# The first norm folded into the projection, routing by eight-largest and index search, and the next batch's projections moved ahead of the second norm

## The chip, the cores and the metric

The kernel runs on one core of one Trainium2 chip. The metric is the time of one execution on the device in microseconds (us). The core has five engines with a queue each: TensorE (PE, matrix products and transposes), VectorE (DVE), ScalarE (ACT), GpSimd (POOL) and SyncE (SP, which only starts transfers). They meet through semaphores: an instruction waits until a count is reached, and adds to a count when it is done.

## The reference

The kernel computes a graph attention layer and a mixture of experts, each behind a norm without learned factors and each with its residual, on 32 graphs of 256 nodes with 128 features:

```python
def _layernorm(x, axis=-1, eps=1e-05):
    return (x - mean(x)) / sqrt(var(x) + eps)

# graph attention, on xn = _layernorm(x)
h = einsum('bnd,od->bno', xn, W)
e = (h @ a_left)[:, :, None] + (h @ a_right)[:, None, :]
e = where(e > 0, e, 0.2 * e)
e = where(adj == 0, -1e9, e)
x = x + einsum('bij,bjd->bid', softmax(e, axis=-1), h)

# mixture of experts, on xf = _layernorm(x), 8 experts of width 512
top_w, top_i = top_k(xf @ Wg + bg, 2)
w = softmax(top_w)
for e in range(8):
    out += w_dense[:, e:e + 1] * (gelu(xf @ W1[e] + b1[e]) @ W2[e] + b2[e])
x = x + out
```

## The kernel before

The program has three stages. The **graph stage** goes over eight batches of four graphs (1024 nodes, 8 tiles of 128). For a batch it normalises, projects, builds the scores, takes the softmax and adds the residual; then it normalises again, computes eight logits for each node, picks the two largest, ranks the nodes of each expert, and packs each node's row (two float16 halves and its number). GpSimd then scatters the rows to the region of their expert in memory: 16 indirect transfers for a batch, eight for the first choices and eight for the second, each with 128 rows. The **expert stage** loads 71 tiles of 256 rows, runs the expert's two layers on them and scatters the results back. The **last stage** reads each node's two results, weighs and adds them.

Each engine's program is written out by hand, and nothing reorders it. A function `batch(i, j, l, ...)` exists on PE, ACT and DVE. It works on three batches at once: the scores of batch `i`, the residual and the second norm's statistics of `j = i - 1`, and the routing of `l = i - 2`. In what follows a "round" is one call of `batch` with all three; there are rounds i = 2 to 7, and a last call with `i` None. A round on DVE runs in this order: `residual` of the first two graphs of j, `mask` (the adjacency turned into 0 or -1e30), `right_scores` (adds the right score and takes the row maximum), routing, `residual` of the other two, `right_scores` of the other two, `destinations`, `row_maxima`, `rows` (which completes the pack of l and lets POOL begin), `statistics` of j, `leaky` (the leaky rectifier, four operations), `factors` (a chain of small operations for 1/sqrt(var + eps)) and `second_norm`.

The parts that the change and the prediction touch:

- `normalise` (ACT, L412): xn = x times rstd plus shift for batch i + 1, eight tiles. `turn_first` and `project` on PE take their input from it; `project` also makes the right scores with one product against `wr_rep`, and signals `s_hr`, for which `right_scores` (DVE, L833) waits.
- `copy_h` (ACT, L427): the projected rows from PSUM into `h_sb`, one instruction of 258 columns for a graph.
- `second_norm`: in the rounds shown the first four tiles are made by DVE (L862) and the last four by ACT (L455). `turn_second(j, 0)` on PE waits for the first four (`s_xn2[0]`), `turn_second(l, 1)` for the last four; `route` computes the logits from both.
- routing on DVE (`first_choice`, `second_choice`, `choose`, L872 to L894): maximum, comparison, product with a ramp, maximum, comparison, twice over; `picks` is the sum of both choices. `rank` on PE waits for it.
- `scatter` (POOL, L369) and `low_weights` (POOL, L378: the low halves of one expert's weights, two subtractions). The scatter of batch b waits for `s_pack`; two pack buffers alternate, and the expert stage starts only when all 128 scatters have landed.

All these are plain queues: a function that waits on PE holds everything written behind it.

## Time and profile before

| | |
|---|---|
| median of 3 runs | 540.44 us (539.71 to 540.45) |
| the profiled execution's own time | 540.64 us |
| its span, first to last instruction | 538.9 us |
| busy in the span: DVE, PE, POOL, ACT | 436.1, 334.7, 317.3, 312.4 us |
| instructions | 12316 |

The busy figures are sums over three stages with different limits, so none of them names the bound. In the profile a row of a timeline gives the start and the length of a group of instructions, and in brackets the idle time ahead of it with what ended it.

### The profile page before, as it was taken

To read this page: it belongs to the slowest core of one execution; us is meant where nothing else is said; L and a number is where in the kernel's file an instruction comes from. 1 tells how busy PE (TensorE), PEld (TensorE's weight loads), DVE (VectorE), ACT (ScalarE), POOL (GpSimd) and SP (SyncE) were. 2 spreads that over 40 slices of the span, in tenths; PEclk is the share of its full clock that TensorE was granted. 3 is DMA by queue.
4 is the path that set the end of the run, shared out by engine and by line. 5 is a ranking of instruction groups with operands and counts; after the bars stand their busy time and mean duration, and the time that the engine had idled before them with its cause. 6 is when DMAs were issued, how large, how long until landed. Compare 5 with 4: busy or idle time off the path is not lost.

```text
span 538.9 us, 12316 instructions
## 1 busy us (share of the span) xinstructions
PE 334.7 (62%) x3465; PEld 306.5 (57%) x3465; DVE 436.1 (81%) x1304; ACT 312.4 (58%) x713; POOL 317.3 (59%) x302
## 2 busy tenths in 40 slices
PE   1646839393939485230029999999999999910000
PEld 1535739392938474230018999999999999910000
DVE  5988999989998889868009999998999999910897
ACT  3478888788888958311017767776776777600000
POOL 2000128787878788886723777777777777774000
PEclk9768797788879787755559999999999999975555
DMA  8963041424223111111425655554454443112996
GB/s 264 320 154 119 0 123 42 157 58 143 89 75 114 50 44 47 44 44 49 127 50 72 109 100 106 109 105 98 94 92 96 95 84 75 51 42 78 334 345 181
DMA packets 115313, 58.98 MB, mean 109 GB/s; under 512 B 63995, under 2 KB 108960, under 8 KB 115252
## 3 DMA queue, kind: packets, MB, share of 16 engines
q1 hardware_dynamic: 97872, 36.63, 28.8%
q0 software_dynamic: 8640, 16.87, 10.5%
q10 hardware_dynamic: 8740, 4.72, 2.9%
q8 instruction: 32, 0.52, 0.4%
q14 instruction: 29, 0.24, 0.2%
HBM read 25.85 MB, written 23.94 MB: 92 GB/s over the span
## 4 chain that ended last, share of the span: by engine, by line
POOL 51%; issue 29%; DVE 5%; DMA 5%; SPq 3%; PE 2%; ACT 2%; DVEq 1%; POOLq 1%; ACTq 0%
POOL expert_rows L369 25%; POOL expert_out L392 22%; DVE X L1116 4%; DMA X<-in_x_dram 3%; SPq L290 2%; POOL w1l L378 2%; POOL w2l L378 2%; DMA wf<-expert_out 1%; DVEq L1116 1%; POOLq L392 1%; PE bank L619 1%; ACT xn L412 1%; PE bank L628 1%; SPq L286 1%; SPq L284 1%
## 5 line engine op out<-in xcount | busy, mean ns | idle before, releaser
L392 POOL DMA_INDIRECT expert_out<-y_sb,tag x142 | 158.0, 1113 | 60.9 <-issue 42.7
L562 ACT ACTIVATE S<-bank,b1T,inv 128x256 f32<-128x256 f32 x284 | 137.4, 564 | 82.4 <-PE bank L723 82.2
L737 PE MATMUL bank<-w2h,adj_sb 128*128 x568 | 100.2, 219 | 1.3 <-DVE hl L1087 1.2
L738 PE MATMUL bank<-w2l,adj_sb 128*128 x568 | 99.8, 219 | 0.0
L739 PE MATMUL bank<-w2h,hl 128*128 x568 | 99.8, 219 | 0.0
L721 PE MATMUL bank<-xT,w1h 128*128 128x256 f16 x284 | 78.4, 276 | 31.9 <-DMA xT<-expert_rows 31.9
L1087 DVE SCALAR_TENSOR_TENSOR hl<-S,scale,adj_sb 128x1024 f16<-128x1024 f32 x71 | 91.2, 1284 | 2.5
L1085 DVE TENSOR_SCALAR adj_sb<-S,scale 128x1024 f16<-128x1024 f32 x71 | 61.9, 872 | 35.2 <-ACT S L562 32.5
L369 POOL DMA_INDIRECT expert_rows<-pack_even,target_even x64 | 68.7, 1074 | 36.3 <-issue 18.3
L369 POOL DMA_INDIRECT expert_rows<-pack_odd,target_odd x64 | 68.4, 1069 | 23.0 <-issue 20.0
L723 PE MATMUL bank<-xT,w1l 128*128 128x256 f16 x284 | 78.3, 276 | 0.0
L722 PE MATMUL bank<-xT,w1h 128*128 128x256 f16 x284 | 78.3, 276 | 0.0
L619 PE MATMUL bank<-ident,S 128*128 128x128 f32 x128 | 28.8, 378 | 58.2 <-ACT S L441 58.2
L737 PEld LDWEIGHTS bank<-w2h,adj_sb 128*128 128x128 f16 x568 | 55.5, 98 | 3.6 <-issue 2.6
L619 PEld LDWEIGHTS bank<-ident,S 128*128 128x128 f32 x128 | 21.4, 196 | 62.5 <-ACT S L441 62.5
L1116 DVE SCALAR_TENSOR_TENSOR X<-wf,wts,X 128x128 f32 x128 | 35.3, 347 | 26.1 <-DMA wf<-expert_out 23.1
L738 PEld LDWEIGHTS bank<-w2l,adj_sb 128*128 128x128 f16 x568 | 55.5, 98 | 1.5 <-issue 0.2
L739 PEld LDWEIGHTS bank<-w2h,hl 128*128 128x128 f16 x568 | 55.5, 98 | 0.0
L721 PEld LDWEIGHTS bank<-xT,w1h 128*128 x284 | 28.1, 99 | 34.7 <-issue 32.0
L628 PE MATMUL bank<-h_sb,pT 128*128 128x128 f32 x256 | 46.1, 347 | 0.6 <-DVE rmax L833 0.6
L628 PEld LDWEIGHTS bank<-h_sb,pT 128*128 128x128 f32 x256 | 42.8, 257 | 1.8 <-issue 1.0
L1096 DVE SCALAR_TENSOR_TENSOR y_sb<-bank,inv,b_rep 128x256 f32<-128x256 f32 x71 | 33.9, 478 | 1.8 <-PE bank L739 1.2
(147 smaller groups left out, 678.0 us busy)
## 6 DMA issues: line engine op xcount, KB each, us to landing
adj_sb<-in_adj_dram SPq DMA_DIRECT2D x8, 1024.0 KB
wf<-expert_out SPq DMA_DIRECT2D x32, 256.0 KB, 5.8
X<-in_x_dram SPq DMA_DIRECT2D x8, 512.0 KB, 7.8
out_dram<-X ACTq DMA_DIRECT2D x16, 256.0 KB, 5.8
expert_out<-y_sb,tag POOLq DMA_INDIRECT x142
wf<-in_L_ffn_W_dram SPq DMA_DIRECT2D x1, 2048.0 KB, 12.8
xT<-expert_rows SPq DMA_TRANSPOSE x71
tag<-expert_rows SPq DMA_DIRECT2D x71, 1.0 KB
```

What stands on the lines that cost most here:

```text
L369: pool.indirect_dma_start(rows_d[:, :], bass.IndirectOffsetOnAxis(ap=targets[b % 2][:, c, t:t + 1], axis=0), packs[b % 2][:, c, t, :], Non ...
L392: pool.indirect_dma_start(y_d[:, :], bass.IndirectOffsetOnAxis(ap=tag[:, s % TS, half, :].bitcast(U32), axis=0), y_sb[:, s % YR, half * P: ...
L562: ins = act.activation(hid[:, k, c * T:(c + 1) * T], Z[k][c // 2][:, (c % 2) * T:(c % 2 + 1) * T], ACT.Gelu, bias=b1T[:, bass.ds(e * C + c ...
L628: last = pe.matmul(AR[g % 2][:, t * P:(t + 1) * P], pT[:, g, n * N + t * P:n * N + (t + 1) * P], h_sb[:, g, n, 0:D], start=(n == 0), stop= ...
L721: pe.matmul(z, hi, xT[:, s % XS, 0:T], start=True, stop=False)
L722: pe.matmul(z, hi, xT[:, s % XS, T:2 * T], start=False, stop=False)
L723: last = pe.matmul(z, lo, xT[:, s % XS, 0:T], start=False, stop=True)
L737: pe.matmul(y, hh[:, u % 4, at], hi, start=(c == 0), stop=False)
L738: pe.matmul(y, hh[:, u % 4, at], lo, start=False, stop=False)
L739: last = pe.matmul(y, hl[:, u % 4, at], hi, start=False, stop=(c == C - 1))
L1087: dve.scalar_tensor_tensor(hl[:, k, :], hid[:, s % 2, :], scale[:, 2:3], hh[:, k, :], ALU.mult, ALU.subtract).then_inc(s_split, 1)
L1116: last = dve.scalar_tensor_tensor(xt, yf[:, k, c, t, :], wts[:, c, bass.ds(q * FT + t, 1)], xt, ALU.mult, ALU.add)
```

## The change

1. **First norm folded into the projection.** The projection's weights are centred once (each row less its mean), so that the mean of x drops out of the product; `turn_first` takes X itself, and `copy_h` multiplies by rstd as it copies, now one instruction of 130 columns for each tile (two for a graph). `normalise`, `xn` and the first norm's shift are gone. The right scores are column 130 of the projected rows; a new PE function `right` spreads them with two products against the identity.
2. **Routing.** `choices` takes the eight largest logits of each tile, sorted (`max`), and their places (`max_index`), one instruction each for a tile as the code is written, and makes both choices' masks with one comparison. The eight statistics of the batch after next stand in its gaps, all behind the wait for the logits; four stood ahead of it.
3. **Order.** `project(i + 1, 0)` and `project(i + 1, 1)` with their copies stand at the end of the round, ahead of `turn_second(j, 0)` on PE and of `second_norm(j)` on ACT. In every round with an `i`, all eight tiles of the second norm are made by ACT; in the last call both engines make four.
4. **Start-up.** Transfers are in another order, so that x of batch 2 and the adjacency of batch 1 come ahead of W2. The two searches for the weights' largest value move: W1's behind `row_maxima(0)` and W2's into the second call; `scales` moves into the second call too, and each expert's weights are split a round later. `low_weights(b)` now stands between the two halves of each batch's scatter, for b = 0 to 7; it was once ahead of all and then seven times between.

The diff, cut to its core:

```diff
+            sp.dma_start(wg[:, :], Wg).then_inc(s_wl, 16)
             load_x(1)
             sp.dma_start(w1f[:, :].rearrange("p (e h) -> p e h", e=E), W1.rearrange("e d h -> d e h")
                          ).then_inc(s_w1, 16)
+            load_x(2)
+            sp.wait_ge(s_mask, G)
+            load_adj(1)
+            load_x(3)
             sp.dma_start(w2f[:, :].rearrange("p (k d) -> p k d", d=D), W2.rearrange("e (c p) d -> p (e c) d", p=P)
                          ).then_inc(s_w2, 16)
-
...
+            for b in range(2, NB):
                 sp.wait_ge(s_mask, b * G)
                 load_adj(b)
...
+                if b + 2 < NB:
+                    load_x(b + 2)
...
-            low_weights(0)
             for b in range(NB):
                 scatter(b, 0, s_pack)
-                if b + 1 < NB:
-                    low_weights(b + 1)
+                low_weights(b)
                 scatter(b, 1, s_pack2)
...
             def copy_h(i, g):
-                act.wait_ge(s_hr, i * G + (g + 1))
-                act.activation(h_sb[:, g, :, :], HB[g % 2][:, 0:GT * (D + 1)].rearrange("p (t d) -> p t d", t=GT),
-                               ACT.Copy).then_inc(s_h, 1)
+                act.wait_ge(s_hm, i * G + (g + 1))
+                act.wait_ge(s_rstd, i + 1)
+                for t in range(GT):
+                    n = g * GT + t
+                    last = act.activation(h_sb[:, g, t, :], HB[g % 2][:, t * (D + 2):(t + 1) * (D + 2)], ACT.Copy,
+                                          scale=rstd[:, i % 2 * 2, n:n + 1])
+                last.then_inc(s_h, 1)
...
+            def second_norm(j, shared):
                 act.wait_ge(s_rstd2, j + 1)
                 act.sem_inc(s_aturn, 1)
-                for t in range(2 * GT, BT):
-                    last = act.activation(xn2[:, t, :], X[:, bass.ds(j * BT + t, 1), :], ACT.Identity,
-                                          bias=shift[:, 1, t:t + 1], scale=rstd[:, 1, t:t + 1])
-                last.then_inc(s_xn2[1], 1)
+                for t in range(2 * GT if shared else 0, BT):
+                    last = act.activation(xn2[:, t, :], X[:, j * BT + t, :], ACT.Identity,
+                                          bias=shift[:, t:t + 1], scale=rstd[:, 1, t:t + 1])
+                    if t == 2 * GT - 1 or t == BT - 1:
+                        last.then_inc(s_xn2[t // (2 * GT)], 1)
...
                     add_left(i)
-                    if l is not None:
-                        second_pack(l)
+                if l is not None:
+                    second_pack(l)
+                if i is not None:
                     for g in range(G):
                         probs(i, g)
                         if g >= 1:
                             turned_probs(i, g - 1)
                     turned_probs(i, 3)
-                if l is not None and i is None:
-                    second_pack(l)
+                if i is not None and i + 1 < NB:
+                    copy_h(i + 1, 0)
+                    copy_h(i + 1, 1)
                 if j is not None:
-                    if more:
-                        second_norm(j)
+                    second_norm(j, shared=i is None)
                     turned_second(j, 0)
                     if i is None:
                         turned_second(j, 1)
 
...
+            def right(i, g):
+                pe.wait_ge(s_h, i * G + (g + 1))
+                if i:
                     pe.wait_ge(s_x1, (i - 1) * G + (g + 1))
-                pe.matmul(AR[g % 2][:, N:2 * N], wr_rep[:, :], xnT[:, g, :], start=True, stop=True
-                          ).then_inc(s_hr, 1)
+                elif g >= 2:
+                    pe.wait_ge(s_s, g - 1)
+                for t in range(GT):
+                    last = pe.matmul(AR[g % 2][:, N + t * P:N + (t + 1) * P],
+                                     h_sb[:, g, t, D + 1:D + 2].broadcast_to([P, P]), ident[:, :],
+                                     start=True, stop=True)
+                last.then_inc(s_hr, 1)
...
-            def batch(i, j, l, more):
-
-
-                if i is not None:
-                    project(i, 0, j is None)
-                    project(i, 1, j is None)
+            def batch(i, j, l):
+                if i is not None:
+                    right(i, 0)
+                    right(i, 1)
...
-                    project(i, 2, j is None)
+                    project(i, 2)
                 if l is not None:
                     rank(l)
                 if i is not None:
-                    project(i, 3, j is None)
-                if more:
+                    project(i, 3)
+                if i is not None and i + 1 < NB:
                     turn_first(i + 1, 1)
                 if i is not None:
+                    right(i, 2)
+                    right(i, 3)
                     turn_probs(i, 0)
                     turn_probs(i, 1)
                     for g in range(2):
                         attend(i, g, i * G + (g + 3))
                         turn_probs(i, g + 2)
+                if i is not None and i + 1 < NB:
+                    project(i + 1, 0)
+                    project(i + 1, 1)
                 if j is not None:
                     turn_second(j, 0, i is not None)
...
-            def second_norm(j, shared):
-
-                for t in range(2 * GT if shared else BT):
-                    last = dve.tensor_scalar(xn2[:, t, :], X[:, bass.ds(j * BT + t, 1), :], mv[:, 1, t, 0:1],
+            def second_norm(j):
+                for t in range(2 * GT):
+                    last = dve.tensor_scalar(xn2[:, t, :], X[:, j * BT + t, :], mv[:, 1, t, 0:1],
                                              rstd[:, 1, t:t + 1], ALU.subtract, ALU.mult)
-                    if t == 2 * GT - 1 or t == BT - 1:
-                        last.then_inc(s_xn2[t // (2 * GT)], 1)
-
...
+            def choices(l, b):
                 if b is not None:
...
-                    for t in range(4):
-                        dve.bn_stats(stats[:, 0, t, :], X[:, bass.ds(b * BT + t, 1), :])
                 dve.wait_ge(s_lg, l + 1)
...
+                rout.beside(dve.tensor_tensor(lg[:, :, :], LOGITS.rearrange("p (t e) -> p t e", e=E),
+                                              bg_rep[:, :].rearrange("p (o e) -> p o e", o=1).broadcast_to([P, BT, E]),
+                                              ALU.add), b, (0, 1))
+                for t in range(BT):
+                    last = dve.max(top[:, t, :], lg[:, t, :])
+                rout.beside(last, b, (2, 3))
+                for t in range(BT):
+                    last = dve.max_index(top_at[:, t, :], top[:, t, :], lg[:, t, :])
+                rout.beside(last, b, (4, 5))
+                rout.beside(dve.tensor_tensor(
+                    oh[:, :, :, :],
+                    ramp[:, :].rearrange("p (c t e) -> p c t e", c=1, t=1).broadcast_to([P, 2, BT, E]),
+                    top_at[:, :, 0:2].rearrange("p t (c o) -> p c t o", o=1).broadcast_to([P, 2, BT, E]),
+                    ALU.is_equal), b, (6, 7))
+                dve.tensor_tensor(picks[:, :, :], oh[:, 0, :, :], oh[:, 1, :, :], ALU.add).then_inc(s_picks, 1)
+                dve.tensor_tensor(gap[:, l * BT:(l + 1) * BT], top[:, :, 1], top[:, :, 0], ALU.subtract)
...
+                if i == 0:
+                    dve.wait_ge(s_x[1], 16)
+                    factors(2, False, statistics(2, 1))
+                    maximum(0, w1f, s_w1)
+                    dve.wait_ge(s_prep, 1)
+                    link(dve.tensor_reduce(wmax[:, 2:3], b1T[:, 0:E * C], AX, ALU.max, apply_absolute_value=True), s_v)
+                    dve.tensor_copy(wmax[:, 3:4], wmax[:, 2:3])
+                if i == 1:
+                    maximum(1, w2f, s_w2).then_inc(s_amax, 1)
...
+                if i == 1:
                     scales()
...
+                if i is None:
+                    second_norm(j)
```

Around the end of a round the program of PE reads as follows before the change. `S` is turned into `pT` by the rows with `ident,S`; the rows with `xn` are the second norm's tiles (buffer numbers are left out), those with `wT` are `project` and those with `wr_rep` the right scores:

```order
L619 MATMUL bank<-ident,S 128x128 x4
L637 MATMUL bank<-ident,xn 128x128 x4
L603 MATMUL bank<-wT,xnT 128x129 x2
L610 MATMUL bank<-xnT,wr_rep 128x256
L603 MATMUL bank<-wT,xnT 128x129 x2
L610 MATMUL bank<-xnT,wr_rep 128x256
L637 MATMUL bank<-ident,xn 128x128 x4
L644 MATMUL bank<-wg,xn2T 128x8 x8
```

And after it, where the rows with `ident,h_sb` are `right`:

```order
L601 MATMUL bank<-ident,S 128x128 x4
L579 MATMUL bank<-wT,xT_g 128x130 x4
L619 MATMUL bank<-ident,xn 128x128 x4
L590 MATMUL bank<-ident,h_sb 128x128 x4
L619 MATMUL bank<-ident,xn 128x128 x4
L626 MATMUL bank<-wg,xn2T 128x8 x8
```

Before, the first half of the second norm's tiles (`turn_second(j, 0)`) is followed by projections and right scores, two graphs' worth. After, the projections stand ahead of `turn_second(j, 0)`, and `right`, which alone gives `s_hr` now, stands behind it.

The same place on ACT before the change, from the last two copies of `pT` on, where `xn` by L455 is the second norm and by L412 the first:

```order
L423 ACTIVATE pT<-bank 128x512 x2
L455 ACTIVATE xn<-X,shift,rstd 128x128 x4
L447 ACTIVATE xn2T<-bank 128x512
L427 ACTIVATE h_sb<-bank 128x258 x2
L447 ACTIVATE xn2T<-bank 128x512
L412 ACTIVATE xn<-X,shift,rstd 128x128 x8
```

And after it, where `xn` by L443 is the second norm, eight tiles:

```order
L408 ACTIVATE pT<-bank 128x512 x2
L415 ACTIVATE h_sb<-bank,rstd 128x130 x4
L443 ACTIVATE xn<-X,shift,rstd 128x128 x8
L436 ACTIVATE xn2T<-bank 128x512 x2
L465 ACTIVATE w1h<-wf,scale 128x512
```

The four copies of `h_sb` moved ahead of the second norm, the second norm has eight tiles on ACT where it had four, and the eight operations of the first norm are gone from behind it.

## Rows read from the trace of the kernel before

**Rows 1.** Stretch of 30 us: engines' busy time (and instructions), granted clock, DMA.

```profile
110.00:140.00 30.00, 20.46 (x147) 18.80 (x146) 27.12 (x124) 24.93 (x64) 23.14 (x22) 0.84 0.31 95
```

**Rows 2.** Page, part 4: the chain that ended last, by line.

```profile
POOL expert_rows L369 25%; POOL expert_out L392 22%; DVE X L1116 4%; DMA X<-in_x_dram 3%; SPq L290 2%; POOL w1l L378 2%; POOL w2l L378 2%; DMA wf<-expert_out 1%; DVEq L1116 1%; POOLq L392 1%; PE bank L619 1%; ACT xn L412 1%; PE bank L628 1%
```

**Rows 3.** Timeline of POOL, one round (start us, length us, what, idle before).

```profile
129.25 0.96 POOL L369 DMA_INDIRECT expert_rows<-pack_even,target_even  x1 [1.48 <-DVE target_even L920]
130.52 3.23 POOL L369 DMA_INDIRECT expert_rows<-pack_even,target_even  x1 [0.30 <-issue]
...
143.80 0.98 POOL L369 DMA_INDIRECT expert_rows<-pack_even,target_even  x1 [0.17 <-issue]
...
152.68 0.95 POOL L369 DMA_INDIRECT expert_rows<-pack_even,target_even  x1 [0.31 <-issue]
```

**Rows 4.** Timeline of DVE, one round.

```profile
104.49 2.48 DVE L849 SCALAR_TENSOR_TENSOR S<-S 128x512 f32<-128x512 f32 x4
...
111.08 1.11 DVE L862 TENSOR_SCALAR xn<-X,mv,rstd 128x128 f32<-128x128 f32 x4 [0.25 <-DVE shift L814]
...
115.11 0.42 DVE L833 CUSTOM_DVE_ANT_0 S<-S,bank 128x256 f32<-128x256 f32 x1 [0.45 <-PE bank L610]
...
119.12 0.20 DVE L885 TENSOR_TENSOR lg<-bank,bg_rep 128x64 f32<-128x64 f32 x1
...
122.45 0.23 DVE L893 TENSOR_TENSOR picks<-oh 128x64 bf16<-128x64 f32 x1
...
130.44 2.48 DVE L849 SCALAR_TENSOR_TENSOR S<-S 128x512 f32<-128x512 f32 x4
```

**Rows 5.** Timeline of POOL, its last three batches.

```profile
205.41 0.95 POOL L369 DMA_INDIRECT expert_rows<-pack_odd,target_odd  x1 [0.31 <-issue]
...
229.40 0.96 POOL L369 DMA_INDIRECT expert_rows<-pack_even,target_even  x1 [0.30 <-issue]
...
251.96 0.96 POOL L369 DMA_INDIRECT expert_rows<-pack_odd,target_odd  x1 [0.30 <-issue]
...
272.46 0.95 POOL L369 DMA_INDIRECT expert_rows<-pack_odd,target_odd  x1 [0.30 <-issue]
```

**Rows 6.** Timeline of ACT, end of a round and start of the next.

```profile
113.64 0.60 ACT L423 ACTIVATE pT<-bank 128x512 f32<-128x512 f32 x1 [1.22 <-PE bank L619]
114.13 1.64 ACT L455 ACTIVATE xn<-X,shift,rstd 128x128 f32<-128x128 f32 x4
...
116.15 0.65 ACT L427 ACTIVATE h_sb<-bank 128x258 f32<-128x258 f32 x2
...
117.16 3.19 ACT L412 ACTIVATE xn<-X,shift,rstd 128x128 f32<-128x128 f32 x8
```

**Rows 7.** Timeline of PE, around the same time.

```profile
113.44 0.60 PE L637 MATMUL bank<-ident,xn 128*128 128x128 f32 x4
113.87 0.61 PE L603 MATMUL bank<-wT,xnT 128*128 128x129 f32 x4
...
116.32 2.08 PE L644 MATMUL bank<-wg,xn2T 128*128 128x8 f32 x16
```

**Rows 8.** Groups of DVE by line and form: busy us, mean ns of one, idle before.

```profile
L800 DVE BATCH_NORM_AGGREGATE mv<-stats 128x2 f32<-128x6 f32 x128 | 9.7, 153 | 0.4 <-DVE stats L791 0.2
L924 DVE TENSOR_REDUCE wmax<-wf 128x1 f32<-128x4096 f32 x2 | 8.8, 4412 | 0.0
```

**Rows 9.** Timeline of DVE, start-up: statistics, first and second `leaky`, first pack.

```profile
32.02 1.64 DVE L791 BATCH_NORM_STATS2 stats<-X 128x6 f32<-128x128 f32 x8 [1.47 <-DMA X<-in_x_dram]
33.58 2.48 DVE L849 SCALAR_TENSOR_TENSOR S<-S 128x512 f32<-128x512 f32 x4
...
53.00 2.49 DVE L849 SCALAR_TENSOR_TENSOR S<-S 128x512 f32<-128x512 f32 x4
...
76.86 0.17 DVE L920 CAST target_even<-target_f 128x16 uint32<-128x16 f32 x1
```

**Rows 10.** Timeline of DVE: the pack of batch 5 complete.

```profile
204.26 0.17 DVE L920 CAST target_odd<-target_f 128x16 uint32<-128x16 f32 x1
```

313 lines of the change are left out of this document (120 added, 193 removed).

## The prediction

> **What bounds the kernel now.** I read the chain that ended last first, then POOL's timeline, then DVE's, and last those of ACT and PE for one round. In the chain the scatter of expert rows alone holds 25% of the span, some 135 us [rows 2]: the graph stage ends when POOL has issued its 128 scatters. POOL's timeline shows its price: 143.80 to 152.68 is seven scatters, so 1.27 us each, and one scatter a round takes 3.23 us where the others take 0.96, the one at 130.52, over the time of DVE's `leaky` from 130.44 [rows 3, 4]. Eight scatters ahead of the weights and eight behind make 20.3 us; from 229.40 to 251.96 a batch without that stall took 22.56 [rows 5], so the weights' two subtractions add 2.2; with the stall of 2.3 a full batch costs POOL 24.8 us.
>
> DVE is slightly slower: `leaky` starts at 104.49 and again at 130.44, a round of 25.95 us [rows 4], and DVE was busy for 27.12 of 30 us around it [rows 1]. POOL waits 1.48 us for the pack at 129.25, 0.3 of which it spends between any two scatters [rows 3]. Over the last batches POOL is behind and DVE is not waited for: the pack of batch 5 is complete at 204.43 [rows 10], POOL starts on it at 205.41, and works on to the last scatter's end, 272.46 + 0.95 = 273.41 [rows 5]. The profiled execution took 540.64 us, so everything around that, mostly the untouched expert stage, is 267.2 us. (Its own time is 0.2 above the median of the runs shown.) What the reader should carry on: a quicker DVE round gains at most 1.1 us, until POOL's 24.8 binds; a slower one costs in full.
>
> **The round, step by step.** I count from the start L of `leaky`.
>
> *The wait for the right scores.* Before, DVE's `right_scores` begins at 115.11, L + 10.6, after a wait of 0.45 [rows 4]. Its signal hung on PE's first transposes of the second norm at 113.44 [rows 7], whose tiles DVE itself had made from 111.08 on [rows 4]. Now ACT makes them. Its last copy of `pT` starts at 113.64 and its next instruction at 114.13, L + 9.64 [rows 6]. Then come four copies of `h_sb`. An instruction of 130 columns with a scale from memory isn't in the trace: two of 258 columns without one take 0.65 with the overlap, 0.27 each, and a tile of 128 columns with scale and bias from memory 0.39 (eight in 3.19) [rows 6]. So 0.13 (half the columns at one rate) to 0.39; I take 0.26, between them, 1.0 for four. The first four of eight second-norm tiles cost 4 x 0.39 = 1.5. That is L + 12.2. PE then needs 0.43 from its four transposes to the next product and 0.61 for two products of one graph [rows 7], and three handovers of some 0.04 make L + 13.4. That is 2.8 later than before. DVE's own four tiles (1.11 us plus the 0.25 ahead [rows 4]) go, but this gains nothing: DVE only arrives earlier at the same wait, which I expect at some 3.5 us.
>
> *The logits.* ACT finishes all eight tiles at L + 13.75; transposes 0.60 [rows 7], copy 0.60 (as the `pT` copy [rows 6]) and half of the sixteen product rows, 1.1 [rows 7], give L + 16.3 with handovers. DVE needed 4.0 from `right_scores` to the logits (115.11 to 119.12) [rows 4], less the four statistics that moved behind the wait (0.2 each, from eight in 1.64 [rows 9]): L + 16.6 at most. I take L + 16.5.
>
> *Routing.* From logits to `picks` DVE took 3.33 us, and from the logits to the next `leaky` 11.32 [rows 4]. Now this piece holds the sum with the bias and the comparison (0.3 together), all eight statistics (1.6) and 16 instructions that no row shows. Their nearest rows on either side are the statistics' aggregates, 9.7 us for 128, 0.076 each, on six elements [rows 8], and the statistics themselves, 0.205. For eight elements I go nearer the first, 0.13: 2.1 us. Sum 4.1, which is 0.75 more. Behind it, five small operations become three (some 0.4 less), and `right(i, 2)` stands behind `rank`, a projection and four transposes on PE (0.2 of wait). So 11.3 becomes 11.9, and the round 16.5 + 11.9 = 28.4 us.
>
> The Trainium skill (Vector Engine (DVE) Microarchitecture Reference, section 3.9) says that the positions come from a separate `MATCH_VALUE_LOAD` and `FIND_INDEX_8` pass. By it the eight `max_index` would be sixteen instructions, 24 in all: 1.8 us at 0.076 and 3.1 at 0.13, a round of 28.1 to 29.4. No row here shows it.
>
> **The start.** The first `leaky` is at 33.58 and the second at 53.00; the first pack is complete at 77.03 [rows 9]. Up to the first `leaky`, W2's search goes (4.41 [rows 8]), the wait of 1.47 for x goes [rows 9], and DVE's copies of the prepared weights go to ACT (an estimate of 1). Against that, DVE must now wait for the weights' preparation and the first projection, where W1's search and the statistics of batch 1 had filled the time; the bounds are nothing and the 8.8 of both searches [rows 8], and I take 6. So `leaky` comes 1 earlier. In the second call W2's search adds 4.4, `scales` moves in behind `leaky`, and the later right scores add about 1 (the gain from `scales` leaving the first call cancels it nearly): 4.4 in sum. The third call grows like a round, about 2.2. The pack of batch 0 is so complete about 5.5 later, at 82.5.
>
> **The sum.** Packs 1 to 3 follow at 28.4 each; packs 4 and 5 come from rounds without eight statistics (1.6 less, of which 0.3 covered gaps), at 27.1. That is 82.5 + 85.2 + 54.2 = 221.9, 17.5 after the 204.43 of before. Each round is longer than POOL's 24.8, so POOL has no backlog and starts batch 5 at 222.2. From there it is POOL's own: before, 205.41 to 273.41, 68.0 us [rows 5]; now 2.2 more for the weights between the halves of batch 7, and 0.7 more because the whole `leaky` falls on its scatter. Packs 6 and 7 come some 23 and 17 us after each other, under POOL's 24.8; that cover is thin for pack 6 and costs one for one once it is gone. 222.2 + 70.9 = 293.1, and 293.1 + 267.2 = **560.3 us**, 3.7% slower. The transfers' new order costs nothing: the adjacency and x of each later batch are asked for a round ahead. The product with a broadcast column instead of `wr_rep` costs PE the same, and PE waits anyway.
>
> **Rivals.**
> - *Faster.* The removed DVE work counts, because the right scores are there in time; that needs them by L + 9.5, before ACT could have done even its first second-norm tile (L + 9.64). Then POOL paces everything: five batches at 24.8 and 70.9 for three is 194.9 behind the first scatter, and with that at 75 (1 us from the start, 1.4 from the second norm off 77.35) the time is 75 + 194.9 + 267.2 = 537. It turns from a gain to a loss where the first scatter starts after 78.5. DVE's high busy share speaks for it, the order on ACT and PE against it. Chance 0.07.
> - *The eight-largest pair is dear.* 24 instructions at the statistics' 0.205 are 4.9 instead of 2.1, 2.8 on six packs: 577. For: nothing overlaps if each waits for its forerunner's state. Against: all neighbours this small take 0.08. Chance 0.12.
> - *ACT is quicker.* Copies at 0.13 and searches at 0.076 take 0.5 and 0.9 off a round, and less wait at the start 2: 6 x 1.4 + 2 off, 550. Chance 0.13.
> - *No change to measure*: the first rival with its start eaten up. Chance 0.02.
>
> **How the numbers follow.** The forecast as worked out (553 to 569) has 0.66. A measurement of this kernel tells about 0.2% from no change. Faster is the first rival, 0.07; the same 0.02; slower all else, 0.91. The range leaves out the faster rival and most of the dear one: 547 to 574.
>
> **What the profile would show.** Right: DVE idle 3 to 4 us ahead of `right_scores` in every round, released by PE's `right`; `leaky` 28 us apart; POOL idle some 3 us ahead of each batch up to batch 5; one DVE idle before the logits of about 1 us. Wrong: `leaky` under 26 us apart; `right_scores` without a wait; POOL back to back from batch 1 on; instructions of `max` over 0.2 us apart.

## The result, and the profile after

The changed kernel takes **562.7 us** (median of 4 runs, 562.29 to 564.41) against 540.28 (4 runs): ratio 1.042, 95% interval 1.040 to 1.044. Forecast were 560.3 us and a range of 547 to 574. The profiled execution of after took 564.41 us, 23.8 more than the one of before, and the sums below are made against it. The ratios leave out runs in a slow state, over 1.5% above the fastest of their kernel; there is one, of a later experiment (550.2 us).

The chain that ended last, by line, now has entries of the start that before it hadn't: a DMA of `wg` and DVE's search of the weights [rows 2].

```profile
POOL expert_rows L365 24%; POOL expert_out L386 22%; DVE X L1067 4%; POOL w1l L374 2%; DMA wg<-in_L_ffn_Wg_dram 2%; POOL w2l L374 2%; DVE wmax L900 2%; DMA wf<-expert_out 1%; DVEq L1067 1%; PE bank L610 1%; POOLq L386 1%; DVE stats L777 1%;
```

POOL's timeline: first scatter, first subtraction, the first scatters of four batches, and the last scatter.

```profile
87.18 1.31 POOL L365 DMA_INDIRECT expert_rows<-pack_even,target_even  x1 [30.86 <-DVE target_even L896]
...
106.40 1.14 POOL L374 TENSOR_TENSOR w1l<-wf,w1h 128x512 f16<-128x512 f32 x1 [6.97 <-issue]
...
171.93 0.96 POOL L365 DMA_INDIRECT expert_rows<-pack_odd,target_odd  x1 [2.17 <-DVE target_odd L896]
...
198.26 0.96 POOL L365 DMA_INDIRECT expert_rows<-pack_even,target_even  x1 [1.67 <-DVE target_even L896]
...
224.55 0.96 POOL L365 DMA_INDIRECT expert_rows<-pack_odd,target_odd  x1 [1.87 <-DVE target_odd L896]
...
250.28 0.95 POOL L365 DMA_INDIRECT expert_rows<-pack_even,target_even  x1 [1.18 <-DVE target_even L896]
...
295.45 0.96 POOL L365 DMA_INDIRECT expert_rows<-pack_odd,target_odd  x1 [0.30 <-issue]
```

Batch 5 starts at 224.55 where it was 205.41 [rows 5], and the last scatter ends at 296.41, 23.0 later; around it lie 268.0 us (267.2 before). The 23.0 are made up so: the first pack is complete 9.8 later (77.03 [rows 9], now 86.86); from there to the pack of batch 5 it takes 137.4 instead of 127.4, 10.0 more; POOL takes that pack up after 0.3 us instead of 1.0, 0.7 less; and from there to the end it takes 71.9 instead of 68.0, 3.9 more.

One round of DVE, beside [rows 4]:

```profile
116.45 2.48 DVE L836 SCALAR_TENSOR_TENSOR S<-S 128x512 f32<-128x512 f32 x4
...
130.37 0.42 DVE L820 CUSTOM_DVE_ANT_0 S<-S,bank 128x256 f32<-128x256 f32 x1 [3.65 <-PE bank L590]
...
131.74 2.52 DVE L812 TENSOR_SCALAR S<-adj_sb 128x512 f32<-128x512 int32 x2
134.19 0.21 DVE L857 TENSOR_TENSOR lg<-bank,bg_rep 128x64 f32<-128x64 f32 x1
134.32 0.47 DVE L770 BATCH_NORM_STATS2 stats<-X 128x6 f32<-128x128 f32 x2
134.71 0.62 DVE L861 MAX8 top<-lg 128x8 f32<-128x8 f32 x8
...
137.70 0.20 DVE L871 TENSOR_TENSOR picks<-oh 128x64 bf16<-128x64 f32 x1
...
140.80 0.42 DVE L820 CUSTOM_DVE_ANT_0 S<-S,bank 128x256 f32<-128x256 f32 x1 [1.61 <-PE bank L590]
...
146.34 1.27 DVE L836 SCALAR_TENSOR_TENSOR S<-S 128x512 f32<-128x512 f32 x2
```

The wait for PE's `right` is there, 3.65 us. The eight `max` take 0.62 together. The two masks at 131.74 take 2.52 us, where the same two take 0.75 in other rounds, while POOL subtracts weights (131.36 to 133.6). So DVE reaches the logits late, and `picks` too. What PE does meanwhile is in the busy times by stretch (columns: PE, PEld, DVE, ACT, POOL busy, then the granted clock, where 1.00 is 2.4 GHz and 0.50 is 1.2, then DMA):

```profile
134.45:136.45 2.00, 1.37 (x13) 1.17 (x11) 2.00 (x24) 1.05 (x4) 1.39 (x3) 1.00 0.37 87
136.45:138.45 2.00, 0.49 (x11) 0.50 (x12) 2.00 (x15) 1.02 (x2) 1.70 (x2) 1.00 1.04 340
138.45:140.45 2.00, 2.00 (x13) 2.00 (x13) 0.74 (x4) 1.39 (x4) 1.39 (x3) 0.61 1.07 335
140.45:142.45 2.00, 0.91 (x5) 0.61 (x3) 1.65 (x10) 1.05 (x2) 1.61 (x2) 0.50 0.72 223
```

PE stood still for 2.14 us until `picks` came, then its clock fell to 1.2 GHz, and `right` of the last two graphs took 1.91 where it takes 1.16: DVE waited 1.61 for it (0.88 in the next round). The pause alone does not decide: one round earlier PE stood still for 2.41 us at the same place, and the clock stayed. The two rounds:

```profile
108.85 0.20 PE L633 MATMUL bank<-picks,before 128*128 128x64 bf16 x1 [2.41 <-DVE picks L871]
...
110.06 1.16 PE L590 MATMUL bank<-ident,h_sb 128*128 128x128 f32 x8
...
137.96 0.20 PE L633 MATMUL bank<-picks,before 128*128 128x64 bf16 x1 [2.14 <-DVE picks L871]
...
139.44 1.91 PE L590 MATMUL bank<-ident,h_sb 128*128 128x128 f32 x8
```

On ACT, the list that the prediction counted; on PE, behind it, the first transposes of the second norm, `right`, and the second transposes (one round earlier; before, [rows 6, 7]):

```profile
96.99 1.14 ACT L415 ACTIVATE h_sb<-bank,rstd 128x130 f32<-128x130 f32 x4
98.00 3.19 ACT L443 ACTIVATE xn<-X,shift,rstd 128x128 f32<-128x128 f32 x8
```

```profile
99.70 0.66 PE L619 MATMUL bank<-ident,xn 128*128 128x128 f32 x4 [2.35 <-ACT xn L443]
100.20 1.06 PE L590 MATMUL bank<-ident,h_sb 128*128 128x128 f32 x8
101.24 0.66 PE L619 MATMUL bank<-ident,xn 128*128 128x128 f32 x4
```

The start, on DVE, beside [rows 9]:

```profile
7.25 1.65 DVE L777 BATCH_NORM_STATS2 stats<-X 128x6 f32<-128x128 f32 x8 [3.76 <-DMA X<-in_x_dram]
...
18.20 0.42 DVE L820 CUSTOM_DVE_ANT_0 S<-S,bank 128x256 f32<-128x256 f32 x1 [4.10 <-issue]
...
21.73 0.42 DVE L820 CUSTOM_DVE_ANT_0 S<-S,bank 128x256 f32<-128x256 f32 x1 [1.90 <-issue]
...
34.74 2.48 DVE L836 SCALAR_TENSOR_TENSOR S<-S 128x512 f32<-128x512 f32 x4
...
51.38 4.41 DVE L900 TENSOR_REDUCE wmax<-wf 128x1 f32<-128x4096 f32 x1
...
86.69 0.17 DVE L896 CAST target_even<-target_f 128x16 uint32<-128x16 f32 x1
```

By the program the waits of 4.10 and 1.90 us are for PE's `right`. PE itself begins late: it may turn the biases (`b_in`) and go on to x only when the small transfers have landed. The change asks for `wg`, 4 KB, behind the adjacency of 1 MB, and the order before asked for it ahead. First after, then before, where the same transposes follow at 9.10:

```profile
11.98 0.32 PE L681 MATMUL bank<-ident,b_in 34*128 34x34 f32 x1 [6.89 <-DMA wg<-in_L_ffn_Wg_dram]
```

```profile
8.72 0.45 PE L583 MATMUL bank<-ident,w_in 128*128 128x128 f32 x1 [8.72 <-DMA b_in<-in_L_ffn_b_dram]
```

### The profile page after: what moved, and what is told of

Same layout as the page of the kernel before. It is cut to its first block, busy times and chain, and to the rows that moved or that the text cites. A ratio compares the mean times of both kernels' runs of the same rounds, so it can differ in the third digit from the quotient of the medians.

```text
span 562.7 us, 12544 instructions
## 1 busy us (share of the span) xinstructions
PE 338.1 (60%) x3529; PEld 314.1 (56%) x3529; DVE 409.9 (73%) x1351; ACT 309.8 (55%) x719; POOL 319.0 (57%) x301
## 3 DMA queue, kind: packets, MB, share of 16 engines
q1 hardware_dynamic: 97872, 36.63, 27.7%
q10 hardware_dynamic: 8740, 4.72, 2.8%
## 4 chain that ended last, share of the span: by engine, by line
POOL 49%; issue 31%; DVE 8%; DMA 4%; PE 3%; DVEq 1%; POOLq 1%; ACT 1%; SPq 1%; ACTq 0%
POOL expert_rows L365 24%; POOL expert_out L386 22%; DVE X L1067 4%; POOL w1l L374 2%; DMA wg<-in_L_ffn_Wg_dram 2%; POOL w2l L374 2%; DVE wmax L900 2%; DMA wf<-expert_out 1%; DVEq L1067 1%; PE bank L610 1%; POOLq L386 1%; DVE stats L777 1%; DVE S L820 1%; PE bank L571 1%; PE bank L601 1%
## 5 line engine op out<-in xcount | busy, mean ns | idle before, releaser
L547 ACT ACTIVATE S<-bank,b1T,inv 128x256 f32<-128x256 f32 x284 | 137.4, 564 | 84.6 <-PE bank L716 84.4
L365 POOL DMA_INDIRECT expert_rows<-pack_even,target_even x64 | 71.1, 1111 | 52.9 <-DVE target_even L896 35.2
L365 POOL DMA_INDIRECT expert_rows<-pack_odd,target_odd x64 | 66.7, 1043 | 24.0 <-issue 20.0
L1067 DVE SCALAR_TENSOR_TENSOR X<-wf,wts,X 128x128 f32 x128 | 35.3, 347 | 26.6 <-DMA wf<-expert_out 24.2
L820 DVE CUSTOM_DVE_ANT_0 S<-S,bank 128x256 f32<-128x256 f32 x64 | 23.5, 418 | 36.4 <-PE bank L590 27.3
L714 PEld LDWEIGHTS bank<-xT,w1h 128*128 x284 | 28.1, 99 | 36.9 <-issue 34.1
## 6 DMA issues: line engine op xcount, KB each, us to landing
wf<-in_L_ffn_W_dram SPq DMA_DIRECT2D x1, 2048.0 KB, 13.9
```

The costliest lines, as they stand in the source:

```text
L365: pool.indirect_dma_start(rows_d[:, :], bass.IndirectOffsetOnAxis(ap=targets[b % 2][:, c, t:t + 1], axis=0), packs[b % 2][:, c, t, :], Non ...
L547: ins = act.activation(hid[:, k, c * T:(c + 1) * T], Z[k][c // 2][:, (c % 2) * T:(c % 2 + 1) * T], ACT.Gelu, bias=b1T[:, bass.ds(e * C + c ...
L714: pe.matmul(z, hi, xT[:, s % XS, 0:T], start=True, stop=False)
L1067: last = dve.scalar_tensor_tensor(xt, yf[:, k, c, t, :], wts[:, c, bass.ds(q * FT + t, 1)], xt, ALU.mult, ALU.add)
```

## The experiments

My theory: ACT's list (copies, then eight tiles) makes the rounds long, and the start costs as much again. Rivals: the loss is in the start alone, or in the eight-largest pair; later also PE's clock and POOL. Each time is the median of its runs; the ratio is to runs of the kernel before on the same chip. The experiments ran on three chips, where the kernel before took 540.0, 540.8 and 540.9 us, so a difference of under 1 us between two experiments says nothing. No run isolates the folded norm (part 1 of the change) in the order of before.

**Second norm shared again (DVE's four tiles in every round).**

```diff
-                    second_norm(j, shared=i is None)
+                    second_norm(j, shared=True)
...
-                if i is None:
+                if j is not None:
                     second_norm(j)
```

> The changed kernel with one edit: DVE makes the first four tiles of the second norm in every round again, and ACT only the last four. My theory (ACT's list is the cost: four copies of h_sb and eight tiles stand ahead of PE's transposes and products) says that the first transposes lose their wait for four tiles of 0.40 us on ACT, the right scores begin some 1.5 us earlier after the start of leaky, the logits 1.6 us earlier, and each of six rounds is shorter by that: 562.7 - 6 x 1.6 = 553 us. If the loss sits in the start-up instead (the first pack at 86.9 us instead of 77.0), the rounds gain nothing and the time stays at 562. If the eight-largest pair is what costs, it stays at 562 too.

557.5 us (1.033, interval 1.029 to 1.036): 5 gained where 10 were expected. The right scores begin at L + 11.0 and the third call falls from 29.5 to 24.6 us, but the rounds behind it from 27.5 only to 27.1. ACT's tiles count, but something takes the rest. The trace names one part: PE now pauses 0.82 us for ACT ahead of the second transposes, and in the rounds behind the third call its clock then falls; the sixteen attention products take 3.5 to 3.7 us in four of them, against 2.03 in the same rounds of the changed kernel:

```profile
124.89 3.61 PE L610 MATMUL bank<-h_sb,pT 128*128 128x128 f32 x16
```

**PE's order alone.**

```diff
+                    right(i + 1, 0)
+                    right(i + 1, 1)
                 if j is not None:
                     turn_second(j, 0, i is not None)
```

(and gone from the head of `batch`, but for i = 0)

> The changed kernel with PE's order alone changed: the products right(i+1, 0) and right(i+1, 1) are issued ahead of the first transposes of the second norm, not behind them. ACT keeps all eight tiles. My theory (ACT's list is the cost, through the logits as much as through the right scores): the wait ahead of right_scores shrinks by some 2 us, and most of it comes back as a wait for the logits, since ACT's eighth tile does not move; only rounds in which DVE was itself late at the logits gain, 0 to 1 us each: 560 us (557 to 562.7). The rival, that the wait for the right scores itself is the loss, gives 2.2 us for each of six rounds: 549.

572.2 us (1.058, interval 1.054 to 1.062), 9.5 slower than the changed kernel: both sides of the expectation missed. The wait for the right scores fell to 1.2 us as foreseen; the logits did not stay but moved from L + 15.4 to L + 17.5, and the longest rounds took 30.3 to 30.6 us. PE now paused three times for ACT in a row (0.31, 0.82, 0.88 us), and then worked at half the clock:

```profile
162.53 0.66 PE L619 MATMUL bank<-ident,xn 128*128 128x128 f32 x4 [0.82 <-ACT xn L443]
164.07 0.66 PE L619 MATMUL bank<-ident,xn 128*128 128x128 f32 x4 [0.88 <-ACT xn L443]
164.56 2.73 PE L626 MATMUL bank<-wg,xn2T 128*128 128x8 f32 x16
```

The sixteen logit products take 1.94 us in the changed kernel.

**The same, with PE's pauses filled** by transposes of the identity that nobody reads.

```diff
+                    if i is not None:
+                        busy(8)
                     turn_second(j, 0, i is not None)
+                    if i is not None:
+                        busy(8)
```

> The kernel with the right products ahead of the transposes (572.2 us), and in PE's two gaps behind them eight transposes each of the identity into a bank that nobody reads then: work that does nothing but keep PE busy. Theory of the clock: in that kernel the granted clock is 0.50 from 135.4 to 141.4 us, just after PE had waited three times for ACT, so the sixteen logit products take 2.73 us instead of 1.94 and the attention products 3.12 instead of 2.03; with the gaps filled the clock stays at 1.0, and each round gets back about 2 us and more behind it: 556 to 560 us. Rival, the order itself costs (PE blocked behind h_sb): the time stays at 572, or grows by what the fillers take beyond the gaps, up to 576.

557.8 us (1.034, interval 1.028 to 1.040): useless work on PE gains 14.4 us, and this kernel is 5 us faster than the changed one. One round each, without and with the filler:

```profile
119.00:149.00 30.00, 20.34 (x121) 18.89 (x121) 21.78 (x115) 20.84 (x54) 20.56 (x20) 0.73 0.31 93
```

```profile
113.00:140.00 27.00, 17.41 (x137) 15.96 (x137) 21.03 (x118) 21.50 (x56) 21.64 (x21) 0.88 0.35 104
```

PE has 16 instructions more and is busy 2.9 us less, in windows of 30 and 27 us, about one round each. With nothing else changed, that shows the clock as the cause of what the reordering lost.

**The filler in the changed kernel itself** (18 transposes in its gap of 2.35 us).

```diff
+                    if i is not None:
+                        busy(18)
                     turn_second(j, 0, i is not None)
```

> The changed kernel itself, with 18 transposes of the identity in PE's gap between its two projections and the first transposes of the second norm (2.35 us of waiting in a round), into a bank that nobody reads then; nothing else. Theory that the clock has a share in the changed kernel too: the granted clock stays at 1.0 through the logits and right(i, 2), rounds such as the one of 29.9 us, where it fell to 0.5 ahead of right(i, 2), become like the one of 28.1, and the others stay: 562.7 - 2 to 4 = 560 us. Theory that the clock costs nothing here (ACT's tiles set the time alone): 562.7, or up to 565 where the fillers take longer than the gap.

561.1 us (1.037, interval 1.035 to 1.039): 1.6 gained, or 2.3 by the distances to the kernel before on each chip. In the changed kernel the clock has a small share by way of this gap, and that share lies in the third call, which falls from 29.5 to 26.6 us. There the clock now stays at 2.4 GHz; without the filler it fell behind this gap. The logit products of that call in the changed kernel, and with the filler:

```profile
71.69 3.42 PE L626 MATMUL bank<-wg,xn2T 128*128 128x8 f32 x16
```

```profile
72.66 1.97 PE L630 MATMUL bank<-wg,xn2T 128*128 128x8 f32 x16
```

The fall shown above follows the other pause, the one ahead of `rank`, and that one is not filled here. A round of 29.8 us remains.

**Eight tiles on DVE, none on ACT.**

```diff
-                    second_norm(j, shared=i is None)
...
-                for t in range(2 * GT):
+                for t in range(BT):
...
-                if i is None:
+                if j is not None:
                     second_norm(j)
```

> The changed kernel with one edit: DVE makes all eight tiles of the second norm in every round, right behind the factors, and ACT makes none. Theory of ACT's list: PE's transposes no longer wait for ACT's tiles, the right scores begin when the four copies and the products are done, L + 11, the logits come by L + 13.5, and the eight tiles cost DVE 2.14 us that lie in a wait of 3.65: a round of about 25.7 instead of 27.5 us, 562.7 - 6 x 2 = 551 us. Theory of the clock, which goes further: PE has no gap between its projections and the transposes any more, its granted clock stays at 1.0 where it fell to 0.5 in the runs with a gap, and the waits for right(i, 2) go too: 547 to 549. Rival, DVE's load is the bound: with 2.1 us more of work on DVE than the changed kernel, and 1.1 more than with the norm shared (557.5), it would be 562 or more.

557.4 us (1.031, interval 1.028 to 1.033). The rounds did more than was expected: the pack of batch 5 follows the first one after 122.7 us, 24.5 a round, quicker than in the kernel before (25.5), and the logits come at L + 13.1. So DVE's extra tiles lie in the wait. But the time did not follow, since now POOL is behind from its first scatter to its last:

```profile
103.85 1.15 POOL L374 TENSOR_TENSOR w1l<-wf,w1h 128x512 f16<-128x512 f32 x1 [7.03 <-issue]
```

From its first scatter at 84.51 to its last one's end at 288.97 it waits for no pack, and 7.03 us of that it stands still ahead of its first subtraction. The expectation had the rounds right and forgot POOL: its first pack comes late, and everything behind it has POOL's pace.

**The start alone** (W1's search and batch 1's statistics ahead of the first right scores, W2's behind the second call's first pairs, `wg` asked for ahead of the adjacency).

```diff
+            sp.dma_start(wg[:, :], Wg).then_inc(s_wl, 16)
             load_adj(0)
-            sp.dma_start(wg[:, :], Wg).then_inc(s_wl, 16)
...
+                    if i == 0:
+                        dve.wait_ge(s_x[1], 16)
+                        factors(2, False, statistics(2, 1))
+                        maximum(0, w1f, s_w1)
...
                     right_scores(i, 0)
                     right_scores(i, 1)
+                    if i == 1:
+                        maximum(1, w2f, s_w2).then_inc(s_amax, 1)
```

> The changed kernel with the start alone changed: the statistics of batch 1 and the search of W1 stand between the mask and the first right scores again, the search of W2 behind the second pair of right scores of the second call, ahead of its masks' users as before the residuals, and wg is asked for ahead of the adjacency. The start-up theory: DVE's waits of 4.1 and 1.9 us ahead of the first right scores are filled by work of 9 us, the first leaky comes some 5 to 6 us earlier, all packs follow, and the rounds stay as they are (27.5 us on the mean): 557. If the start is hidden anyway behind later waits: 562.7.

555.8 us (1.029, interval 1.025 to 1.032), 6.9 gained. DVE's search now lies where the wait of 4.10 was, and the first pack is back where it was before the change:

```profile
18.19 4.42 DVE L900 TENSOR_REDUCE wmax<-wf 128x1 f32<-128x4096 f32 x1 [0.15 <-DMA wf<-in_L_ffn_W_dram]
...
22.94 0.42 DVE L820 CUSTOM_DVE_ANT_0 S<-S,bank 128x256 f32<-128x256 f32 x1
...
28.79 2.54 DVE L836 SCALAR_TENSOR_TENSOR S<-S 128x512 f32<-128x512 f32 x4
...
76.75 0.17 DVE L896 CAST target_even<-target_f 128x16 uint32<-128x16 f32 x1
```

Of the 9.9 us that the pack gained 6.9 arrive: the rounds stay long (27.7). The run changes two things at once, and no run separates them: DVE's waits are filled, and PE begins at 8.00 instead of 11.98, as `wg` is no longer behind the adjacency. By the rows of the changed kernel the filling covers both waits by itself (some 9 us of work in 6.0 of waiting), and `wg` alone could have given at most the 4.0 by which PE begins earlier; both are estimates.

```profile
8.00 0.32 PE L681 MATMUL bank<-ident,b_in 34*128 34x34 f32 x1 [2.94 <-DMA wg<-in_L_ffn_Wg_dram]
```

**The kernel before with the new routing alone.**

```diff
-                    first_choice(l, i + 2 if more else None)
-                    second_choice(l)
+                    choices(l, i + 2 if more else None)
```

(with `picks_total` and `destinations` as in the change, four statistics ahead of the logits)

> The kernel of before with one part of the change: routing by eight-largest and index search, with the sums and products behind it, and four statistics ahead of the logits as before. From the trace of after, eight max take 0.62 us and eight index searches 1.09, so the piece from the logits to picks should be 2.7 us (3.5 with eight statistics, less four of 0.2) against 3.33, and 0.4 us go behind it: a round about 1 us shorter for DVE, until POOL's 24.8 us a batch bind. That gives 540.3 - 3 to 5, some 536. If the pair is dear beside other work (the rival), the time is 540 or more; 8 x 0.2 more for each of the two forms would be 2.8 us a round, 555.

539.2 us against 540.0 (0.998, interval 0.996 to 0.999). From the logits to `picks` it takes 2.74 us instead of 3.33; the rounds fall from 25.5 to 24.8, and from batch 2 on POOL never waits. The pair is not dear, that rival falls; but of the 0.7 a round little arrives, since POOL's 24.8 bind.

**The kernel before with the new routing, and the last two experts' subtractions behind the last scatter.**

```diff
-                if b + 1 < NB:
+                if b + 1 < NB - 2:
                     low_weights(b + 1)
                 scatter(b, 1, s_pack2)
+            for b in range(NB - 2, NB):
+                low_weights(b)
```

> The kernel of before with the new routing (539.2 us), and the subtractions of the last two experts' weights moved from between the scatters of batches 5 and 6 to behind the last scatter of all, where POOL is idle and PE's first product of the expert stage comes 5.9 us after the last scatter in the trace of before. POOL sets the end of the graph stage in its last batches: two times 2.25 us go from its path, and 4.5 us of subtractions fit into 5.9: 539.2 - 4.5 = 534.7 us. If DVE's packs of batches 6 and 7 come too late to use it, half of it, 537; if the subtractions are not hidden behind the last scatter, 539.

533.4 us (0.986, interval 0.983 to 0.988). The last scatter now ends at 266.55, and the four subtractions lie behind it; PE's first expert product comes at 272.65, 6.1 after the last scatter as before (5.9).

```profile
265.59 0.96 POOL L363 DMA_INDIRECT expert_rows<-pack_odd,target_odd  x1 [0.30 <-issue]
266.58 1.16 POOL L372 TENSOR_TENSOR w1l<-wf,w1h 128x512 f16<-128x512 f32 x1
...
269.90 1.14 POOL L372 TENSOR_TENSOR w2l<-wf,w2h 128x512 f16<-128x512 f32 x1
```

**The changed kernel with eight tiles on DVE, the start, and the late subtractions** (the three edits above).

> The changed kernel with four edits together: DVE makes all eight tiles of the second norm, the start has the searches and statistics where they fill the first waits and wg ahead of the adjacency, and the last two experts' subtractions are behind the last scatter. If start (6.9 us by its own run) and tiles (12 or so) add up until POOL's 24.8 us a batch bind, the first scatter is at 77 us or a little earlier, POOL reaches batch 5 at 204 to 205 us and the last scatter ends 66.2 later: 204.7 + 66.2 + 267.2 = 538 us. If the first pack also comes earlier by what the tiles give the third call, 2 us, 536. If the parts hide one another, 545.

546.9 us (1.012, interval 1.009 to 1.016). The packs come as hoped (75.9 the first, 200.7 that of batch 5), but again POOL waits for none of them, and stands still for 7.28 us at 95.55. That is most of the difference of 8.9 to the expectation.

**The same, with a small subtraction on POOL early.**

```diff
             pool.partition_all_reduce(wmax_all[:, :], wmax[:, :], P, RMAX).then_inc(s_gmax, 1)
+            pool.tensor_tensor(idle[:, :], ones[:, 0:8], ones[:, 8:16], ALU.subtract)
```

> The kernel with start, eight tiles and late subtractions together (546.9 us) and one instruction more: a subtraction of eight columns on POOL directly behind its reduction over the partitions, 20 us ahead of the first scatter. In all traces of the changed order POOL stands still for some 7 us ahead of its first subtraction (6.97 in the changed kernel, 7.28 in this one at 95.55 us), inside the scatters, and in the trace of before 6.8 ahead of the first one too, but there POOL had nothing else to do. If that is a price of the first such instruction behind the reduction, it now falls into idle time, and with POOL back to back from the first scatter on it is all gained: 540 us. If the 7 us belong to that place among the scatters, 547.

543.1 us (1.003, interval 1.000 to 1.005; nine runs from 538.3 to 545.0, one at 550.2). The standstill moved as foreseen, to 54.71, and none is left among the scatters:

```profile
46.61 0.39 POOL L361 PARTITION_ALL_REDUCE wmax_all<-wmax  x1 [42.09 <-DVE wmax L905]
54.71 0.77 POOL L362 TENSOR_TENSOR idle<-ones 128x8 f32<-128x8 f32 x1 [7.72 <-issue]
```

Some four of the seven us arrive, though the runs of each of the two kernels spread over some 7 to 8 us. POOL now waits 6.9 us for three packs, as DVE's rounds became longer (26.8 and 28.1 instead of 24.9 and 25.1). POOL's subtractions moved on against DVE's work and fall on its masks:

```profile
140.73 3.55 DVE L816 TENSOR_SCALAR S<-adj_sb 128x512 f32<-128x512 int32 x2
```

**More subtractions behind the last scatter**, in the kernel before with the new routing: experts 3 to 7, W1's parts first.

```diff
+                if b + 1 < 3:
+                    low_weights(b + 1)
...
+            for n in range(2):
+                for b in range(3, NB):
+                    low_weights(b, (n,))
```

> The kernel of before with the new routing, and more subtractions behind the last scatter: those of experts 3 to 7 instead of 6 and 7, first the five of W1 (5 x 1.13 = 5.6 us, against the 5.9 that PE waits there anyway), then the five of W2, whose results PE wants three tiles later. POOL loses three more pairs of 1.13 each from the scatters of batches 2 to 4: its batch falls from 24.8 to about 22.7 us, and DVE's round of 25 us sets the pace up to the pack of batch 5 (201.1 us in the run with two pairs moved). From there one batch with the stall under leaky and two without: 201.4 + 22.9 + 2 x 20.3 = 264.9, against 266.55: 531.7 us. If the subtractions reach past PE's wait, 533 to 535.

532.0 us (0.984, interval 0.982 to 0.986), 1.6% faster than the kernel before and the quickest of all. The last scatter ends at 264.28; PE's first product comes at 271.48, 7.2 us behind it instead of 6.1. The traces show why: PE's program waits there for the subtractions of W1. They end at 269.88, 1.60 ahead of the product; in the run with two experts moved all four end at 271.04, 1.61 ahead of it, and in the last run below the five end at 275.34, again 1.61 ahead. So the five reach past PE's wait, by 1.1 to 1.3 us.

**All finds in the changed kernel** (eight tiles, start, early subtraction, experts 3 to 7 behind).

> The changed kernel with everything that the runs found: eight tiles of the second norm on DVE, the searches and wg in the start, the early small subtraction on POOL, and the subtractions of experts 3 to 7 behind the last scatter, W1's ahead of W2's. With POOL's batch at some 22.9 us DVE's round of 24.9 sets the pace; its pack of batch 5 is at 200.7 us, then 22.9 + 2 x 20.3 and 267.2: 531.5 us, as the kernel of before with the cheap routing. If POOL's stalls under the eight tiles count, 534.

539.6 us (0.997, interval 0.996 to 0.999), 8 more than expected. The mask at 87.74 takes 3.54 us beside POOL's subtraction at 88.71, and that round takes 28.1. A second round, of 26.8 us, has a mask of 3.55. The changed order can so be brought level with the kernel before, but it stays 7.5 us behind the old order with the same finds. From the first pack to that of batch 5 it takes 128.0 us against 121.9. Masks are stretched in both (3.54 and 3.55 here, 2.91 and 2.21 there), so they are only a part of those 6.1; the rest stays open.

## Why the prediction was right, step by step

The direction, the place (ACT's list of copies and tiles ahead of PE's transposes) and the range held. That the number came within 2.4 us of the median is in part luck: the start was put too low and the rounds too high. And one step was wrong outright, that the transfers' new order costs nothing.

*The wait for the right scores.* Forecast L + 13.4 and a wait of some 3.5; measured L + 12.7 to 13.9, and 3.55 to 3.66 of wait in five rounds. The copies are 0.253 each (0.26 taken), the tiles 0.40; ACT reaches the copies at L + 8.7 (9.64 taken), and at L + 9.9 in the round shown, and the right scores follow 4.0 behind that in both. That this list counts is shown by the eight-tile run: one edit, rounds of 24.5 instead of 27.5 on the mean, or 26.8 where nothing disturbs.

*The logits.* Forecast L + 16.5. Measured L + 15.4 to 16.1 with 0.58 of wait in the four rounds where the mask is not slowed, so the sum has 0.4 to 1.1 too much; where it is slowed L + 17.7 without a wait.

*Routing.* 16 instructions at 0.13 were 2.1 us; 24 were measured, 0.62 for the eight `max` and 1.09 for the others, 1.7 in all. The wait for `right(i, 2)`, forecast 0.2, was 0.88 in three rounds, 0.46 and 1.61 in the others. From the logits to `picks`, with all eight statistics, it took 3.5 where POOL did not subtract, 4.1 forecast. The Trainium skill (Vector Engine (DVE) Microarchitecture Reference, section 3.9) has the positions found by a `MATCH_VALUE_LOAD` and `FIND_INDEX_8` pass of its own; by that the trace agrees, with eight of each, and their 1.7 us lie just below the low end worked out from it.

*The round.* This is where misses cancel, which is luck. The first three rounds took 28.13, 29.89 and 26.78, a sum of 84.8 for the forecast 85.2. But the undisturbed one is 26.8, not 28.4. The other two were longer by something that is not in the sum: POOL's subtractions, which fell on DVE's comparison and `picks` (1.06 and 0.77 us instead of 0.27 and 0.20, at 106.64) in the one round and on its masks in the other, and there, behind the late `picks`, a fall of PE's clock. The last two rounds took 26.3, forecast 27.1.

*The start.* The largest miss: pack 0 at 86.86, forecast 82.5. The first `leaky` came 1.2 later, not 1 earlier. The step that failed is "the transfers' new order costs nothing": `wg` holds PE until 11.98 (9.10 before), and x of batch 0, now behind `w_in`, holds DVE's statistics until 7.25 (4.72 before). By the rows the first is what counts, since DVE waits 4.10 us for PE all the same and an earlier x would only have made that wait longer; no run moves either alone. So the added wait of 6, measured at 4.10 + 1.90, is right in size by luck: with x 2.5 earlier it would have been some 8.5 (an estimate). The second call added 4.6 (4.4 forecast). The third added 4.0 (2.2): three waits of DVE for PE sum to 6.9 us in it, and PE's granted clock is 1.2 GHz for six us, which the sum has nowhere; in the filler run, where the clock stays up, this call takes 2.9 less:

```profile
74.80:80.80 6.00, 6.00 (x36) 5.94 (x36) 5.02 (x41) 0.92 (x3) 0.00 (x0) 0.50 0.76 231
```

*The end.* Pack 5 at 224.27 (221.9), tail 71.9 (70.9): POOL waited 1.18 us for pack 6, 0.9 more than between any two scatters, the cover that was called thin. So the start was put 4.4 too low and the rounds 2.0 too high, which is the 2.4 at pack 5.

*Rivals.* "Faster" needed the right scores by L + 9.5; they came 3 to 4 later. Its sum also lacks POOL's 7 us of standstill ahead of its first subtraction, which in the eight-tile run lie in POOL's path. "The pair is dear" is excluded by the routing run.

*The signs.* DVE's waits ahead of `right_scores` are as said. `leaky` came 26.3 to 29.9 apart, not 28 each time; POOL waited 1.5 to 2.2 us ahead of batches 2 to 5, not some 3, and not at all ahead of batch 1, where the standstill had made it late.

## What to carry to other kernels

Moving work off a busy engine helps only if the engine that gets it has no list that others wait for: on DVE all eight tiles lay in its wait, and on ACT they cost 3 us a round. Look at what waits for a small transfer before asking for it behind a large one. When an edit lets an engine pause in the middle of a burst on TensorE, count the products behind the pause at both clock levels. Before gaining on the second slowest engine, ask how far behind it the slowest is: in the kernel before, the cheap routing on DVE alone gave 0.8 us, and with POOL's subtractions moved to where POOL had nothing else to do both gave 7 to 9.

## What the runs showed of the hardware

- *TensorE's clock.* In several rounds the granted clock fell from 1.00 to 0.50 after PE had paused for ACT or DVE, and sixteen small products took 2.73 instead of 1.94 us. It did not fall behind every such pause: behind the 2.35 us ahead of the second norm's transposes it fell in the third call (3.42 us for the logit products) and not in the round behind it (1.94). What decides is not shown. Work that nobody reads, in the pauses, brought 14.4 us back in one kernel and 1.6 in another.
- *DVE and POOL.* While POOL subtracts on 512 columns, two masks of DVE take up to 3.55 us instead of 0.75, and a small comparison 1.06 instead of 0.27. This is so in the kernel before too (2.64 us at 141.63). The Trainium skill (SBUF — State Buffer, "Who interferes with whom") calls the port pair that the two share an exclusive lock on which the loser blocks for the whole instruction; the trace agrees, since the masks of 2.52 and 3.55 us end 0.6 and 0.3 us behind the second subtraction, and the comparison 0.2 behind the first.
- *POOL's first subtraction* behind its reduction over the partitions comes after 6.7 to 8.0 us in which it does nothing, in every kernel of the changed order, among the scatters or, with the small subtraction early, ahead of them. The Trainium skill (GPSIMD Engine Reference, 2.1 Instruction dispatch) gives about 6 us for the first call to newly loaded code; the trace's 6.7 to 8.0 us are of that size and somewhat longer, but no run here shows that code is loaded.
